# First cross attention in halves of the systolic array, with a turned result and probabilities scaled by GpSimd

**Profile.** How to read it: one execution, slowest core, us unless ns; L and a number is a source line. 1 busy time by engine, 2 the same in 40 slices (tenths; PEclk the granted TensorE clock), 3 DMA queues, 4 the chain that set the end, 5 groups by cost and what they waited for, 6 DMA issues and landing times. The chain is left out here.

```text
span 3550.6 us, 62941 instructions
## 1 busy us (share of the span) xinstructions
PE 2941.8 (83%) x20103; PEld 2379.6 (67%) x20103; DVE 2011.9 (57%) x4231; ACT 1700.0 (48%) x3898; POOL 1112.0 (31%) x1038
## 2 busy tenths in 40 slices
PE   5999999762499999388888888889659895896998
PEld 3999997552266666377767767768338744775887
DVE  2555553476533333466666665565358837865776
ACT  3666664330122222265655655656357736752332
POOL 2111110002233332443443533433037806750110
PEclk8999998785699999699999999999869997997999
DMA  1111110001366664311111111110000000000001
GB/s 49 33 33 33 33 33 15 13 5 36 111 199 199 199 197 159 124 56 40 52 51 43 60 40 45 58 45 25 26 0 1 1 0 1 1 1 23 23 22 33
DMA packets 114771, 187.69 MB, mean 53 GB/s; under 512 B 21267, under 2 KB 75734, under 8 KB 114022
## 3 DMA queue, kind: packets, MB, share of 16 engines
q1 hardware_dynamic: 95316, 129.14, 11.6%
q0 software_dynamic: 15360, 48.25, 4.9%
q10 hardware_dynamic: 3986, 8.83, 0.7%
HBM read 147.40 MB, written 38.70 MB: 52 GB/s over the span
## 5 line engine op out<-in xcount | busy, mean ns | idle before, releaser
L2542 POOL TENSOR_TENSOR mamba_scan_inp<-mamba_dtu,mamba_scan_b_all 128x512 f32<-128x512 f32 x256 | 319.8, 1274 | 104.0 <-ACT mamba_scan_b_all L2559 50.7
L2667 DVE TENSOR_TENSOR_SCAN mamba_scan_h<-mamba_scan_dec,mamba_scan_inp 128x512 f32<-128x512 f32 x256 | 298.1, 1207 | 30.0 <-ACT mamba_scan_dec L2566 27.2
L1821 PE MATMUL cross_ps_s<-cross_kv_t,cross_q_keys 128*128 128x290 f32 x1536 | 254.6, 307 | 24.4 <-ACT cross_kv_t L2001 18.0
L711 POOL DMA_INDIRECT chosen_rows<-table,top_slots x192 | 181.7, 946 | 283.3 <-DVE chosen_y L821 242.2
L1821 PEld LDWEIGHTS cross_ps_s<-cross_kv_t,cross_q_keys 128*128 128x128 f32 x1536 | 221.1, 191 | 58.2 <-issue 21.9
L1855 PE MATMUL cross_ps_z<-cross_probs_t,cross_kv 128*128 128x512 f32 x768 | 234.2, 434 | 0.0
L361 PE MATMUL moe_experts_pair<-moe_experts_x,moe_experts_wgu 128*128 128x512 f32 x816 | 200.0, 394 | 15.6 <-POOL moe_experts_wd L337 15.6
L2566 ACT ACTIVATE mamba_scan_dec<-mamba_dt,mamba_decay 128x496 f32<-128x496 f32 x256 | 173.3, 679 | 80.1 <-DVE mamba_scan_h L2667 80.1
L1311 POOL TENSOR_TENSOR cross_in_q_own<-cross_Q,cross_in_own 128x512 f32<-128x512 f32 x64 | 67.1, 1049 | 432.1 <-DVE cross_in_q L1506 432.0
L821 DVE TENSOR_SCALAR chosen_y<-chosen_ps_y,chosen_rows 128x256 f32<-128x256 f32 x192 | 81.1, 478 | 208.9 <-PE chosen_ps_y L751 208.9
L2612 PE MATMUL mamba_scan_ps_y<-ident,mamba_scan_weighed 128*128 128x128 f32 x1536 | 196.7, 279 | 0.0
(11 more groups left out here) (333 smaller groups left out, 7055.8 us busy)
## 6 DMA issues: line engine op xcount, KB each, us to landing
chosen_wgu<-in_L_ffn_up SPq DMA_DIRECT2D x64, 384.0 KB, 3.7
y_rows<-chosen_y SPq DMA_DIRECT2D x64, 384.0 KB, 2.5
cross_in_ctx_t<-in_ctx_t SPq DMA_DIRECT2D x64, 257.0 KB, 2.7
cross_raw<-in_ctx SPq DMA_DIRECT2D x64, 256.0 KB, 2.9
cross_kv_tail<-tail_parts SPq DMA_DIRECT2D x64, 99.0 KB
chosen_wd<-in_L_ffn_down SPq DMA_DIRECT2D x64, 96.0 KB
tail_parts<-cross_latent_parts SPq DMA_DIRECT2D x48, 128.0 KB
moe_experts_wgu<-in_L_ffn_up SPq DMA_DIRECT2D x17, 256.0 KB, 2.6
```

What stands on the lines that cost most here:

```text
L711: nc.gpsimd.indirect_dma_start(rows[e % 4][:, r, :], None, table[:, :], bass.IndirectOffsetOnAxis(ap=slots[:, e, r:r + 1], axis=0)).then_i ...
L1821: last = nc.tensor.matmul(ps_s[:, g % 2, 0:COLS], q_keys[a][:, c, s4, g * P:(g + 1) * P], kv_t[s2][b][:, c, :], start=(c == 0 and a + b == 0),
L2542: nc.gpsimd.tensor_tensor(inp[c][:, :], dtu[:, c, q * NQ:(q + 1) * NQ], b_all[s][:, :], ALU.mult).then_inc(fed, 1)
L2667: v.tensor_tensor_scan(h[s][c][:, :], dec[c % 2][:, :], inp[c][:, :], 0.0, ALU.mult, ALU.add).then_inc(scanned, 1)
```

**Timings so far.**

| | before |
|---|---|
| time of the profiled execution | 3552.36 us |
| its span | 3550.6 us |
| TensorE / VectorE / ScalarE / GpSimd busy over the span | 2941.8 / 2011.9 / 1700.0 / 1112.0 us |
| loop of the first cross attention, window 100 to 500 us: TensorE busy, granted clock | 400 of 400 us, 1.00 |
| the same window 100 to 200 us: VectorE, ScalarE, GpSimd busy | 59.11, 68.94, 13.62 us |
| window 600 to 650 us, in `project_rows`: TensorE busy, granted clock | 48.91 us, 0.50 |
| `project_rows` (stage name `cross_out`) matmuls: transposes / bias / projection | 10.0 / 19.5 / 33.2 us |
| matmul of the end row (L1391), per example | 0.69 us |
| GpSimd's mask of the queries (L1311, 128x512), one | 1.05 us |
| clearing of `v_end` on GpSimd (L1301), once | 13.7 us |

**Task.**

```python
def _L0_xattn_ref(q, k, v, Wq, b_q, Wk, b_k, Wv, b_v, Wo, b_o):
    D, H = 256, 16
    DH = D // H
    ...
    Q = (q @ Wq + b_q).reshape(B, Tq, H, DH)
    K = (k @ Wk + b_k).reshape(B, Tk, H, DH)
    V = (v @ Wv + b_v).reshape(B, Tk, H, DH)
    scores = jnp.einsum('bthd,bshd->bhts', Q, K) / jnp.sqrt(jnp.float32(DH))
    P = jax.nn.softmax(scores, axis=-1)
    out = jnp.einsum('bhts,bshd->bthd', P, V).reshape(B, Tq, D)
    return out @ Wo + b_o
...
x = x + _L0_xattn_ref(_layernorm(x), ctx_1024, ctx_1024, ...)   # x 64 x 32 x 256, ctx 64 x 257 x 256
```

**Modification.** Scores: each group of 8 heads is now two tiles, one for each half of the rows of the array (64 each), with 4 x 32 masked query columns instead of 8 x 32. Values: the value rows are the stationary side (64 columns), the turned probabilities the moving side (128 columns), and the two halves write to partitions 0 to 63 and 64 to 127; the result is turned (feature by head and query). VectorE picks each head's own columns with one product and one sum. GpSimd divides the probabilities by their sum before they are transposed, in two passes per example, and copies the end row of the example. The turned result needs no transposes in the last stage, where ScalarE adds the value bias in place and GpSimd adds the output bias to X. `v_end` is cleared during `project_queries`, and the weights of the last stage are loaded in the loop's stage.

```diff
+            if to_zero is not None:
+                @block.gpsimd
+                def _(pool):
+                    nc.gpsimd.memset(to_zero, 0.0).then_inc(zero_set, 1)
...
+def project_attended(nc, stage, X, rows_t, w, b_in, b_out):
+
+    NB = 4
+    CHUNK = 4
     with Space(nc, stage) as sp:
-        w = sp.sb("w", [P, KT, D])
-        b_in = sp.sb("b_in", [P, KT])
...
+                for t in range(TILES):
+                    nc.gpsimd.tensor_tensor(X[:, t, :], X[:, t, :], b_out[:, :], ALU.add).then_inc(biased, 1)
+
+            @block.scalar
+            def _(act):
+                for q in range(TILES // CHUNK):
+                    cut = slice(q * CHUNK * P, (q + 1) * CHUNK * P)
+                    for c in range(KT):
+                        nc.scalar.activation(rows_t[:, c, cut], rows_t[:, c, cut], ACT.Identity, bias=b_in[:, c:c + 1]).then_inc(shifted, 1)
...
+                for t in range(TILES):
+                    if t % CHUNK == 0:
+                        pe.wait_ge(shifted, KT * (t // CHUNK + 1))
+                    if t >= NB:
+                        pe.wait_ge(added, t - NB + 1)
                     for c in range(KT):
-                        last = nc.tensor.transpose(ps_t[t % 2][:, c * P:(c + 1) * P], rows[:, t, c * P:(c + 1) * P], ident[:, :])
-                    last.then_inc(turned, 1)
-
...
+                    dve.wait_ge(biased, t + 1)
+                    nc.vector.tensor_tensor(X[:, t, :], X[:, t, :], ps_y[t % NB][:, 0:D], ALU.add).then_inc(added, 1)
...
+        attended_t = outer.sb("attended_t", [P, KT, TOKENS])
+        v_end = outer.sb("v_end", [GROUPS, BATCH, D])
+        w_out = outer.sb("w_out", [P, KT, D])
+        b_v = outer.sb("b_v", [P, KT])
+        b_out = outer.sb("b_out", [P, D])
+        out_loaded = outer.sem("out_loaded")
+        project_queries(nc, A, XT, Q, "cross0_q", A["L0_xattn_Wq"], A["L0_xattn_b_q"], v_end[:, :, :])
...
+                    for r in range(2):
+                        sync.dma_start(own[r * W:(r + 1) * W, :], A["own4"][r * W:(r + 1) * W, r * HPG:(r + 1) * HPG]).then_inc(own_loaded, 16)
...
+                    sync.dma_start(w_out[:, :, :], A["L0_xattn_Wo"]).then_inc(out_loaded, 16)
+                    sync.dma_start(b_v[:, :], A["L0_xattn_b_v"]).then_inc(out_loaded, 16)
+                    sync.dma_start(b_out[:, :], A["L0_xattn_b_o"].to_broadcast([P, D])).then_inc(out_loaded, 16)
...
-                    nc.gpsimd.memset(v_end[:, :, :], 0.0).then_inc(zeroed, 1)
...
+                    def normalise(t, i, s):
+                        s = s % 2
+                        pool.wait_ge(end_placed, 64)
+                        pool.wait_ge(attended, t + 1)
+                        nc.gpsimd.tensor_copy(v_end_now[s][:, :], v_end[:, bass.ds(t, 1), :].rearrange("g o d -> g (o d)")).then_inc(end_row, 1)
+                        for r in range(2):
+                            pool.wait_ge(summed, t * 2 + (r + 1))
+                            nc.gpsimd.tensor_tensor(
+                                probs[s][:, 2 * r:2 * r + 2, :], probs[s][:, 2 * r:2 * r + 2, :],
+                                row[s][:, 2, 2 * r:2 * r + 2].rearrange("p (g o) -> p g o", o=1).to_broadcast([P, 2, CTX]),
+                                ALU.mult).then_inc(normed, 1)
+
+                    pipelined(pool, BATCH, mask, normalise)
...
-                    pe.wait_ge(end_placed, 64)
-                    pe.wait_ge(zeroed, 9)
+                    pe.wait_ge(zeroed, 8)
...
-                    def score(t, s, g):
+                    def score(t, s, r):
                         s = s % 2
-                        if g == 0:
+                        if r == 0:
                             pe.wait_ge(k_copied, t + 2)
                             pe.wait_ge(q_low, t + 3)
                             pe.wait_ge(k_low, t + 2)
-                        pe.wait_ge(exps, t * GROUPS + (g + 1))
-                        at = (g * P) % (HPC * SEQ)
+                        pe.wait_ge(exps, t * GROUPS + (2 * r + 2))
                         for a, b in PRODUCTS:
-                            last = nc.tensor.matmul(ps_s[g % 2][:, 0:COLS], q_parts[s][a][:, g * HPG // HPC, at:at + P],
-                                                    k_parts[s][b][:, g * HPG // HPC, :], start=(a + b == 0), stop=(b == 1))
-                        last.then_inc(scored, 1)
+                            for half in range(2):
+                                part = slice(half * W, (half + 1) * W)
+                                last = nc.tensor.matmul(ps_s[half][:, 0:COLS], q_parts[s][a][part, r, :], k_parts[s][b][part, r, :],
+                                                        start=(a + b == 0), stop=(b == 1))
+                                if b == 1:
+                                    last.then_inc(scored, 1)
 
                     def transposes(t, s):
                         s = s % 2
-                        pe.wait_ge(exps, t * GROUPS + (GROUPS + 2))
+                        pe.wait_ge(normed, t * 2 + 2)
...
-                        pe.wait_ge(t_copied, t * (FULL + 1) + 2 * (FULL + 1) - 1)
                         pe.wait_ge(extracted, t + 1)
-                        for n in range(FULL):
-                            for g in range(GROUPS):
-                                nc.tensor.matmul(ps_o[:, g * W:(g + 1) * W], probs_t[:, n, g * P:(g + 1) * P],
-                                                 v[s][:, n, g * W:(g + 1) * W], start=(n == 0 and g == 0), stop=False,
-                                                 skip_group_check=True)
                         pe.wait_ge(t_copied, t * (FULL + 1) + 2 * (FULL + 1))
-                        nc.tensor.matmul(ps_o[:, 0:D], end_t[:, :], v_end[:, bass.ds(t, 1), :].rearrange("g o d -> g (o d)"),
-                                         start=False, stop=True, skip_group_check=True).then_inc(attended, 1)
-
-                    def scores_of(t, s, groups):
-                        for g in groups:
-                            score(t, s, g)
+                        pe.wait_ge(end_row, t + 1)
+                        for c in range(KT):
+                            for n in range(FULL):
+                                for half in range(2):
+                                    g = 2 * c + half
+                                    nc.tensor.matmul(ps_o[half * W:(half + 1) * W, c * P:(c + 1) * P], v[s][:, n, g * W:(g + 1) * W],
+                                                     probs_t[:, n, g * P:(g + 1) * P], start=(n == 0), stop=False)
+                            for half in range(2):
+                                g = 2 * c + half
+                                last = nc.tensor.matmul(ps_o[half * W:(half + 1) * W, c * P:(c + 1) * P],
+                                                        v_end_now[s][:, g * W:(g + 1) * W], end_t[:, :], start=False, stop=True)
+                        last.then_inc(attended, 1)
...
-                        for g in range(GROUPS):
-                            if g == 2 and not (isinstance(t, int) and t in (0, BATCH - 1)):
-                                split_ctx(t + 1, s + 1)
+
+                    def maxima(t, s, groups):
+                        for g in groups:
                             dve.wait_ge(scored, t * GROUPS + (2 * GROUPS + g + 1))
-                            nc.vector.tensor_reduce(r[:, 0, g:g + 1], ps_s[g % 2][:, 0:CTX], AX.X, ALU.max, negate=True
+                            nc.vector.tensor_reduce(row[s][:, 0, g:g + 1], ps_s[g % 2][:, 0:CTX], AX.X, ALU.max, negate=True
                                                     ).then_inc(negated, 1)
 
-                    def back(t, i, s):
-                        r = row[s % 2]
-                        dve.wait_ge(exps, t * GROUPS + (GROUPS + 2))
-                        nc.vector.reciprocal(r[:, 2, :], r[:, 1, :]).then_inc(summed, 1)
-                        dve.wait_ge(summed, t + 1)
+                    def invert(t, s, r):
+                        dve.wait_ge(exps, t * GROUPS + (2 * r + 4))
+                        nc.vector.reciprocal(row[s][:, 2, 2 * r:2 * r + 2], row[s][:, 1, 2 * r:2 * r + 2]).then_inc(summed, 1)
+
+                    def extract(t):
                         dve.wait_ge(attended, t + 3)
-                        for h in range(HPG):
-                            rows = slice(h * SEQ, (h + 1) * SEQ)
-                            out = attended_rows[s * SEQ:(s + 1) * SEQ, bass.ds(i, 1), :].rearrange(
-                                "p o (g h d) -> p (o g) h d", g=GROUPS, h=HPG)[:, :, h, :]
-                            nc.vector.tensor_tensor(
-                                out, ps_o[rows, 0:D].rearrange("p (g h d) -> p g h d", g=GROUPS, h=HPG)[:, :, h, :],
-                                r[rows, 2, :].rearrange("p (g o) -> p g o", o=1).to_broadcast([SEQ, GROUPS, HD]),
-                                ALU.mult).then_inc(extracted if h == HPG - 1 else dve_acc, 1)
-
```

(115 more changed lines are left out.)

15 lines of the change are left out of this document (4 added, 11 removed).

**After the run.** Faster: a run takes 1.4% less time than it did.

The changed kernel takes 3507.93 us (median of 4 runs, 3502.93 to 3510.01) against 3553.94 us before (4 runs, 3553.35 to 3561.53): the ratio is 0.9864, with a 95% interval of 0.9847 to 0.9881, so 46 us faster. The profiled execution spans 3505.9 us, against 3550.6 us for the one before: 44.7 us less, which is what the two traces have to account for.

The account below looks back on a forecast made before the run. In place of TensorE, a chain ending in GpSimd's scaling was to bound the loop at 7.6 us per example. Loop, start and last stage summed to 3554 - 29 - 11 - 28 = 3486 us, range 3452 to 3532.

Parts of the forecast that it names:

- Last stage: Behind the loop: bias matmuls (19.5 us) and transposes (10.0 us) go, 4.3 us weight wait covered, some 5.5 back: 28 us.
- the clock staying at half: Last stage: granted clock assumed to stay at half for the 28 us; 16 us more gain if it stays full.
- Loop: 64 examples of the first cross attention: period falls from 8.06 to 7.6 us, 64 x 0.46 = 29 us saved.
- a chain over VectorE and GpSimd: Loop: from transposes through exponentials, context cast, maxima, product, sum, reciprocal to GpSimd's scaling, ending at about 7.6 us.
- TensorE's own work: Loop: overlapping halves take 2.4 us of TensorE work off each example, most of it not arriving as time saved.
- Ideal overlap of two halves: Loop, per example: scores fall from 1.96 to 0.98 us, values 2.00 to 0.85, end row 0.69 to 0.43.
- Start: Before the loop: clearing moves earlier and TensorE's 11.3 us wait for the end rows goes, saving 11 us.
- The slower side: Loop: halves do not overlap, period 9.0 us costs 60 us and leaves 3575 us; chance of slower 0.06.

**Why the prediction was right in sum and wrong in its parts.**

The prediction was 3486 us with a range of 3452 to 3532 us; 3508 us lies inside. It forecast 68 us of gain and 46 came, by parts that it had sized wrongly in both directions. That the sum lies inside the range is partly luck: the start and the loop were to bring 40 us and brought 0.2, and the last stage brought 15.6 us more than its term, for a reason that the prediction did not have.

**The main cause.** The gain is the last stage of the cross attention, 43.6 of the 44.7 us between the two profiled executions, and most of it is one thing: the bias was added by a matmul only one row tall, 1.2 us of each tile's 3.6 us of TensorE time at half clock, and a stage with these matmuls stayed at the granted clock 0.50 although TensorE was busy all the time. With the bias matmul taken out of the kernel before and the bias added by GpSimd, the kernel took 37.8 us less and the stage 26.5 us in place of 62.8; with it put back into the changed kernel, the kernel took 36.4 us more and the stage 53.8 us in place of 19.2. The same matmul 128 rows tall cost 8.3 us, the stage took 27.3 us, and the clock returned to 1.00. The rest of the stage's gain, 6 to 7 us, has two known parts: unused transposes put back into the changed kernel made the stage 3.5 us longer (the kernel's median rose by 1.4 us, within the spread), and the wait ahead of the first matmul fell from 4.35 us, for the weights, to 2.8 us, for the first shift by ScalarE, as the two traces show. The wait had no run of its own.

**Last stage: 28 us forecast, 43.6 measured.** The prediction took the bias matmuls (19.5 us) and transposes (10.0 us) at their rows' durations and assumed "the clock staying at half (16 us more if it stays full)". This step failed on the cause: 28 + 16 us is nearly the measured amount, but the clock did not stay full from the loop. It had fallen to 0.50 before the stage's first matmul in both kernels (at 587 us before, in the wait for the weights; at 579 us after, in the wait for the last scaling), and after the change it rose again at 593 us, which it never did before. The prediction gave the bias matmuls no part in the clock; they cost their own time and, as the run with 128 rows shows, another 28 us through it.

**Loop: 29 us forecast, nothing measured.** The period was to fall from 8.06 to 7.6 us and was 8.09. The prediction saw that a chain over VectorE and GpSimd would take over, and this was right: with the scaling left out the kernel took 3473.57 us, and with the second reciprocal merely moved ahead of the sum 3494.21 us. The size was wrong. Counted from the transposes, the terms were:

| | forecast | measured |
|---|---|---|
| context's low part ready | 4.3 | 4.4 |
| second scores start | not stated | 4.1 |
| second maxima end | 5.2 | 5.5 |
| product and sum end | 6.1 | 6.6 |
| reciprocal ends | 6.3 | 6.7 |
| scaling ends | 7.6 | 8.0 |

The prediction held the maxima back by the context's low part. In fact that part was there at 4.4 and the maxima waited 0.3 us more, for scores that TensorE could only start at 4.10, since values and end rows together took 1.90 us from start to start and not the 1.3 us forecast. The sum that picks the heads took 0.62 us and the second scaling 1.15 to 1.22 us.

**TensorE's own work: 2.4 us per example forecast to go, 1.2 us gone.** This is the step that failed most, and it feeds the loop's: the second scores stand behind the values and the end rows. Ideal overlap of two halves was read off the self attention's small tiles. The scores fell to 80.6/64 = 1.26 us and not 0.98, the values to 1.33 and not 0.85, and the end rows rose to 0.88 in place of falling to 0.43. Weight loading stands still for 0.17 us at five changes of tile shape in a turn: ahead of both score groups, and from values to end rows, back, and to end rows again. By the Trainium skill's page "TensorEngine Tiling (Array Packing)", section "Key Properties", changing the tiling mode, not just the tile, drains TensorE; the trace agrees in so far as loading stops for 0.17 us at such changes, but no run here separates a drain from another cause of these stops. With GpSimd's scaling left out TensorE still needed 7.56 us per example, 0.5 us less than before and not 1.2: the values now wait for the copy of the end column (0.34 us a turn, in the changed kernel too), since half of the end rows stand between them, and the transposes and the keys each take 0.1 us more from their start to the next group's. So even with no scaling at all the change would have brought 34 us more and no more than that.

**Start: 11 us forecast, 8.3 measured, none kept.** TensorE's first keys start 8.3 us earlier, and 3.5 of the old 11.3 us of waiting are now a wait for the context's low part. By the loop's end the lead is 0.2 us. The first example took 3.2 us back: TensorE waited 2.08 us for two exponentials, its granted clock fell to 0.50, and the next keys took 2.95 us in place of 1.62. The turns took 3.0 us. The last example took 1.8 us: the scaling now stands between its exponentials and its transposes, TensorE waited 3.00 us, and its last work ran at 0.50 in place of 1.00.

**The slower side** (halves without overlap, 3575 us) did not happen: both score and value groups became shorter.

**What to carry to other kernels.**

A bias added by a matmul of one row costs more than its own columns: where the granted clock sits at 0.50 under a fully busy TensorE, look for matmuls that use few rows, and give the bias to an idle engine, or make it 128 rows tall (8.3 us here against 36.4 us). When a change takes work off TensorE, write out the chain that then closes the loop with its order on every engine: a reciprocal placed behind an unrelated sum was worth 14 us here. And look at what several small gains at the edges do before adding them up: a lead at the start of a loop is lost if the loop's first and last turns grow, and a new wait of 2 to 3 us there cost the full clock as well.

**What the runs showed of the hardware.**

- TensorE busy for 5.00 of 5.00 us stayed at the granted clock 0.50 for over 50 us while about a third of that time was spent in matmuls one row tall; with the same matmuls 128 rows tall the clock was back at 1.00 by 592 us. Only one row and 128 rows were tried, nothing between. In its section "What's actually happening" the Trainium skill's page "TensorE: Matmul & The Clock Gate" has the clock follow how busy the engine has been; busy by the profile's rows was not enough here, and the measurement decides.
- Two halves of 64 rows or 64 columns overlap in part: 12 score records took 1.26 us per example in place of 1.96, 16 value records 1.33 us, with twice the columns, in place of 2.00.
- At five changes of tile shape in a turn weight loading waits 0.17 us for nothing but issue at the granted clock 1.00, and 0.33 us at three such changes in the last example at 0.50.
- TensorE idle for 2.08 us in the first example and for 3.00 us in the last one was granted 0.50 behind it; in the kernel before, idle for 0.97 us and 1.21 us there, it kept 1.00.
- GpSimd and VectorE slow each other by where they meet. GpSimd's first scaling of an example took 1.04 us and its second 1.15 to 1.22 us; with the reciprocal moved ahead the second took 1.04 us, and VectorE's difference of the query parts beside it 0.89 us in place of 0.40. What makes the one or the other pay was not tried.
